# Down projections: high and low parts of the input in one 512-column product

## What was changed

The high and the low part of a step's hidden values get one tile, `h_parts`, with the part as its outer index; `h_hi` and `h_lo` are views of it. In `down` the first two of the three passes, which have the same weights, become one product with 512 moving columns: the high part's 256, then the low part's 256. It writes the whole bank: high by high into the first half, high by low into the second. The third pass, low weights by high input, stays a product of 256 columns into the first half. `gate_up` keeps its three passes. The two halves of a bank are added where the sums are read: `next_x1T` and `finish` each get a second pair of additions on DVE, behind a wait for the first pair, whose result it reads.

```diff
-        h_hi = [sb(f"h_hi{r}", [P, 2, S], F32R) for r in range(2)]
-        h_lo = [sb(f"h_lo{r}", [P, 2, S], F32R) for r in range(2)]
+        h_parts = [sb(f"h_parts{r}", [P, 2, 2, S], F32R) for r in range(2)]
+        h_hi = [t[:, 0] for t in h_parts]
+        h_lo = [t[:, 1] for t in h_parts]
...
                         in1=xT[:, dc, :], op0=ALU.add, op1=ALU.add)
+                ins.then_inc(s_x1_first, 1)
+                dve.wait_ge(s_x1_first, s + 1)
+                for dc in range(DC):
+                    ins = nc.vector.tensor_tensor(x1T[:, dc, :], sum0_ps[dc][:, S:2 * S], x1T[:, dc, :], ALU.add)
                 ins.then_inc(s_x1T, 1)
...
                     ins = nc.vector.tensor_tensor(total[:, dc, :], out_ps[dc][:, 0:S], total[:, dc, :], ALU.add)
+                ins.then_inc(s_total_first, 1)
+                dve.wait_ge(s_total_first, b + 1)
+                for dc in range(DC):
+                    ins = nc.vector.tensor_tensor(total[:, dc, :], out_ps[dc][:, S:2 * S], total[:, dc, :], ALU.add)
                 ins.then_inc(s_free, 1)
...
+            def two_products(ps, w, h, first, last):
+
+
+                nc.tensor.matmul(ps[:, :].rearrange("p (a s) -> p a s", a=2), w[0], h, start=first, stop=False)
+                return nc.tensor.matmul(ps[:, 0:S], w[1], h[:, 0, :], start=False, stop=last)
...
-                            ins = three_passes(out_ps[dc][:, 0:S],
+                            ins = two_products(out_ps[dc],
                                                (w_hi[place][DOWN][:, at:at + P], w_lo[place][DOWN][:, at:at + P]),
-                                               (h_hi[r][:, c, :], h_lo[r][:, c, :]),
+                                               h_parts[r][:, :, c, :],
                                                first and c == 0, last and c == 1)
```

More of the change, by code:

```diff
@@ L201, in bass_cond_two_layer_kernel @@
         s_h_lo_c0 = sem("last_hidden_chunk0_lo_ready")
+        s_x1_first = sem("x1T_first_halves_added")
         s_x1T = sem("x1T_ready")
@@ L207, in bass_cond_two_layer_kernel @@
         s_res = sem("residual_kept")
+        s_total_first = sem("out_first_halves_added")
         s_y = sem("y_ready")
@@ L794, in down @@
                             col = slice(dc * P, (dc + 1) * P)
-                            ins = three_passes(sum0_ps[dc][:, 0:S],
+                            ins = two_products(sum0_ps[dc],
                                                (down0_hi[:, hc, col], down0_lo[:, hc, col]),
-                                               (h_hi[r][:, c, :], h_lo[r][:, c, :]),
+                                               h_parts[r][:, :, c, :],
                                                hc == 0, hc == HC - 1)
```

## What the kernel has to compute

```python
# first layer: one expert per sample, H = 512
up = jnp.einsum('bsd,bhd->bsh', x, wu) + bu[:, None, :]
gate = jnp.einsum('bsd,bhd->bsh', x, wg) + bg[:, None, :]
hidden = jax.nn.silu(up) * gate
out = jnp.einsum('bsh,bdh->bsd', hidden, wd) + bd[:, None, :]
...
# second layer: shared expert plus two routed ones, I = 1024
g = jnp.einsum('bsh,hi->bsi', x, gate_w)
u = jnp.einsum('bsh,hi->bsi', x, up_w)
return jnp.einsum('bsi,ih->bsh', jax.nn.gelu(g, approximate=True) * u, down_w)
...
x = x + _L0_cond_ref(x, cond_8, ...)
x = x + _L1_cond_ref(x, cond_8, ...)
```

## Baseline

| what | value |
| --- | --- |
| median of 3 runs | 998.9 us (998.85 to 999.32) |
| span of the profiled execution, first to last instruction | 997.0 us |
| the runs' median less that span | 1.9 us |
| PE busy | 979.3 us, 98% of the span, 8124 products |
| DVE busy | 716.9 us, 72% |
| ACT busy | 597.8 us, 60% |
| POOL busy | 22.2 us, 2% |
| DMA | 137.61 MB moved, mean 138 GB/s |

### Profiler output for the unedited kernel

One profiled execution on the slowest core, in us unless ns is written; L12 is line 12 of the kernel. 1 busy time (PEld: TensorE's weight loads), 2 busy tenths in 40 slices (PEclk: granted clock), 3 DMA queues, 4 the chain that ended last, 5 costly groups with the idle time before them and its releaser, 6 DMA issues.

```text
span 997.0 us, 22275 instructions
## 1 busy us (share of the span) xinstructions
PE 979.3 (98%) x8124; PEld 977.7 (98%) x8124; DVE 716.9 (72%) x1044; ACT 597.8 (60%) x890; POOL 22.2 (2%) x22
## 2 busy tenths in 40 slices
PE   6899999999999999999999999999999999999997
PEld 6899999999999999999999999999999999999997
DVE  6876778667687776867667686776777668676663
ACT  6664666656566564665646656565665646666452
POOL 4300000000000000000000000000000000000000
PEclk9999999999999999999999999999999999999999
DMA  9973553635446354543635536354453645432320
GB/s 234 242 190 117 137 168 102 172 105 141 153 135 160 101 152 136 155 150 105 166 117 137 168 107 168 108 141 150 138 157 106 152 131 158 147 109 91 117 85 12
DMA packets 190893, 137.61 MB, mean 138 GB/s; under 512 B 106840, under 2 KB 157088, under 8 KB 190880
## 3 DMA queue, kind: packets, MB, share of 16 engines
q1 hardware_dynamic: 190592, 137.40, 48.8%
q0 software_dynamic: 288, 0.04, 0.0%
HBM read 133.21 MB, written 4.19 MB: 138 GB/s over the span
## 4 chain that ended last, share of the span: by engine, by line
PE 97%; DVE 1%; issue 1%; ACT 0%; DMA 0%; DVEq 0%; ACTq 0%
PE gate_ps L767 11%; PE gate_ps L769 11%; PE up_ps L769 11%; PE up_ps L768 11%; PE up_ps L767 11%; PE gate_ps L768 11%; PE out_ps L767 9%; PE out_ps L769 9%; PE out_ps L768 9%; PE sum_ps L767 2%; PE sum_ps L769 1%; PE sum_ps L768 1%; PE sum_ps L830 1%; DVE h_lo L604 0%; PE up_ps L845 0%
## 5 line engine op out<-in xcount | busy, mean ns | idle before, releaser
L449 ACT ACTIVATE h_hi<-hidden 128x512 fp32r<-128x512 f32 x208 | 131.7, 633 | 191.4 <-PE out_ps L769 74.0
L767 PE MATMUL gate_ps<-x_hi,w_hi_gate 128*128 128x256 f32 x768 | 217.5, 283 | 3.0 <-DVE x_lo L636 1.7
L767 PE MATMUL out_ps<-h_hi,w_hi_down 128*128 128x256 f32 x768 | 217.4, 283 | 1.4 <-DVE h_lo L618 1.4
L769 PE MATMUL gate_ps<-x_hi,w_lo_gate 128*128 128x256 f32 x768 | 217.3, 283 | 0.0
L767 PE MATMUL up_ps<-x_hi,w_hi_up 128*128 128x256 f32 x768 | 217.3, 283 | 0.0
L768 PE MATMUL up_ps<-x_lo,w_hi_up 128*128 128x256 f32 x768 | 217.3, 283 | 0.0
L769 PE MATMUL up_ps<-x_hi,w_lo_up 128*128 128x256 f32 x768 | 217.3, 283 | 0.0
L768 PE MATMUL out_ps<-h_lo,w_hi_down 128*128 128x256 f32 x768 | 217.3, 283 | 0.0
L768 PE MATMUL gate_ps<-x_lo,w_hi_gate 128*128 128x256 f32 x768 | 217.3, 283 | 0.0
L769 PE MATMUL out_ps<-h_hi,w_lo_down 128*128 128x256 f32 x768 | 217.3, 283 | 0.0
L441 ACT ACTIVATE act_out<-gate_ps 128x512 f32<-128x512 f32 x176 | 104.0, 591 | 131.9 <-PE up_ps L769 131.4
(11 more groups left out here) (115 smaller groups left out, 1528.5 us busy)
## 6 DMA issues: line engine op xcount, KB each, us to landing
raw_gate<-n_L_cond_skill_gate_dram SPq DMA_DIRECT2D x64, 512.0 KB, 3.9
raw_up<-in_L_cond_skill_up_dram SPq DMA_DIRECT2D x64, 512.0 KB, 3.9
raw_down<-n_L_cond_skill_down_dram SPq DMA_DIRECT2D x64, 512.0 KB, 3.4
up_raw<-in_L_cond_W_up_dram SPq DMA_DIRECT2D x64, 128.0 KB, 2.8
gate_raw<-in_L_cond_W_gate_dram SPq DMA_DIRECT2D x64, 128.0 KB, 3.4
down_raw<-in_L_cond_W_down_dram SPq DMA_DIRECT2D x64, 128.0 KB, 2.5
x_raw<-in_x_dram SPq DMA_DIRECT2D x64, 64.0 KB, 2.3
out_dram<-y SPq DMA_DIRECT2D x64, 64.0 KB, 1.7
```

The lines of the kernel that those rows point to most:

```text
L449: nc.scalar.activation(h_hi[r][:, :, :].rearrange("p a b -> p (a b)"), hidden[:, r, :, :].rearrange("p a b -> p (a b)"), ACT.Copy).then_in ...
L767: nc.tensor.matmul(ps, w[0], m[0], start=first, stop=False)
L769: return nc.tensor.matmul(ps, w[1], m[0], start=False, stop=last)
```

## Measured

The edit saved 0.58% of the run time.

The changed kernel takes 993.63 us (median of 4 runs, 993.57 to 994.09), the kernel before 999.11 beside it (4 runs, 998.85 to 999.60): a ratio of 0.9942, 95% interval 0.9928 to 0.9956. It is faster by 5.5 us, and the forecast was 17.6. The profiled execution has a span of 991.7 us, against 997.0.

What follows compares the result with a forecast made beforehand. The prediction took PE, the matrix engine, as the bound (979.3 of 997.0 us busy). Span 997.0 - 19.2 (groups) + 0.8 (start) + 0.8 (end) = 979.4, plus 1.9 for the runs' median: 981.3 us, range 976 to 991.

Steps and rivals of the forecast that it cites:

- the pitch of the wide product: On PE in `down`: start to start 0.218 us for 512 columns, bounds 0.2133 and 0.240; forecast pitch 0.213 to 0.222, 56%.
- the 22 ns a group: On PE in `down`: a group costs 0.338 us instead of 0.360, 0.022 less, 19.2 us over 880 groups.
- Counts: Groups of three down products on PE: 896 in all, 56 a looped sample; 880 counted as gaining 0.0218 us each.
- The second keeps its form and I leave it at 0.120: On PE in `down`: the group's remaining 256-column product keeps its pitch of 0.120 us.
- a sign of being wrong: On PE: the narrow product behind a wide one no longer takes 0.12 us.
- The pair at the end: Inserted additions on DVE behind the last product, before transpose and stores: not hidden, +0.8 us.
- The start: First x1T on DVE comes later, delaying the multiply PE awaits at 36.57: +0.8 us, bounds 0 and 1.5.
- The boundary: Between samples on DVE: inserted pair's 0.8 us hidden, the next multiply ending about 0.6 us ahead of PE's third step.
- Columns set the pace: Rival on PE: reading 256 columns takes 0.120 us, wide product 0.240, nothing gained, 1000.5 us; 7%.
- Each product keeps its 0.0133: Rival on PE: weight handover cannot overlap, per product; wide pitch 0.2267, group 0.3467, gain 11.7, time 988.8 us; 27%.
- The wide product is slower than two: Rival on PE: two separated blocks and a whole bank make it 0.250 us, loss 10.4, time 1009 us; 4%.
- the multiply at the boundary: Rival on DVE between samples: multiply comes late; at 1.8 us delay 15 boundaries lose 6.6, time 988 us; 3%.

Runs made afterwards that it cites:

- the additions alone: The changed kernel with the wide product split again into two of 256 columns writing the two halves, second pair of additions kept: 999.97 us, ratio 1.0007 to before.
- the parts side by side: The changed kernel with each chunk's high and low part adjacent, so the wide product reads one block of 512 columns: 993.85 us, ratio 0.9948 to before.
- the group of 640 columns: The changed kernel with a wide product of 384 columns, 192 of each part, the last 64 of each left out: 947.33 us.
- the wide product alone: The changed kernel without the third pass (low weights by high input): 912.68 us.
- before with zeros: The kernel before, with zeros as moving side of the second layer's gate and up products and of all down products: 999.34 us.
- the old ends: The changed kernel with three products and no second pair in the first sample's first layer and the whole last sample: 994.70 us, ratio 0.9959 to before.

## Looking back

### Why the prediction was wrong

**The step that failed** is the pitch of the wide product. The prediction said "At 2.4 GHz 256 columns are 256 clocks, 0.1067 us, if a column takes one clock (an estimate); 0.0133 is then something else", concluded that "the load, running beside a product that reads a column per clock, ends slightly later than the columns do", and took 0.218. In its place the runs show that these columns take longer than a clock each (0.4375 to 0.459 ns, by the two laws above, where a clock is 0.4167), and that their distance in memory moves the price:

| columns of the down products | wide, mean | narrow, mean | wide / 512, ns |
| --- | --- | --- | --- |
| fp32r, 8 bytes apart | 0.4515 | 0.228 | 0.88 |
| fp32r, 4 bytes apart (the changed kernel) | 0.235 | 0.117 | 0.459 |
| bf16, 4 bytes apart | 0.228 | 0.113 | 0.445 |
| bf16, 2 bytes apart | 0.218 | 0.109 | 0.426 |

Two pairs in it differ in the distance alone, and in each the farther columns are slower. The bf16 means hold the first wide product of each step; the others take 0.225 and 0.216, 0.44 and 0.42 ns a column. The load is excluded by its floor of 0.106, and a wide product leaves the load beside it twice the time and is no cheaper per column. The blocks, the data and the adding are excluded each by a run of their own. Traffic of the other engines is not it either. In the last `down` of the changed kernel they and the DMA stand still (columns as in the earlier trace rows), and the wide products there still take 0.234, 0.241 and 0.236:

```profile
984.39:985.46 1.07, 1.07 (x8) 0.93 (x6) 0.00 (x0) 0.00 (x0) 0.00 (x0) 1.00 0.00 0
```

Of the 22 ns a group that I meant to win, 8 came. The rest of what I had taken for overhead is in the columns, of which none were left out: 512 of them at 0.4375 to 0.459 ns are 0.224 to 0.235 us, where I had put 0.2133. The text ahead calls the parts' format the one that PE takes at full rate; in the same products it runs at 0.459 ns a column, and packed bf16 at 0.426.

How the rows misled: I read the warm-up's 0.112 as 256 clocks and 5 ns of overhead beside a load. The same number is also 256 units of 0.4375 ns, a price per unit 5% above a clock, and that reading gives 0.224 for 512 and would have forbidden 0.218. The other row said it outright: eight 256-column products at 0.1175 after a stall are 0.459 ns a column, the measured price of the wide product. I had 0.235 from that row as an upper bound and left it there. The lesson is about the reading: a row with only one width cannot divide a pitch into columns and overhead, and I divided it with a clock.

The Trainium skill ("TensorE: Matmul & The Clock Gate", section "Back-to-back issue gap") gives N/2.4 + 2.5 ns. The traces agree for packed two-byte columns, with 216 and 109 ns; for the kernel's 4-byte columns they disagree, with 235 and 117. The Trainium skill ("Advanced Engine Details and Errata", section "SBUF Cachelines") says that at least two accesses to the same 16-byte line are needed to absorb the memory's latency, and that the stride it bears depends on the type. For the moving columns two are not enough: at 8 bytes two share such a line, and a column takes 0.88 ns in place of 0.46; even four to a line are 5 to 10% above a clock. The second agrees: taking every second place costs the two-byte type 4% (0.216 to 0.225) and the four-byte type 92% (0.235 to 0.4515).

**The other terms, by the prediction's steps.**
- *Counts:* 896 groups, 56 in a sample, as predicted. A group gained 0.447 / 56 = 0.008, not 0.0218. That is two parts: the wide product takes 0.235 for 0.240, and the narrow one 0.117 for 0.120.
- *"The second keeps its form and I leave it at 0.120":* off by 0.003, which the prediction had named as a sign of being wrong. Gate and up products kept their 0.120 on average, but they now vary from 0.116 to 0.125, where before all of them kept 0.120.
- *The pair at the end:* +0.8 forecast, +0.79 measured. The run with the additions alone puts both ends at 1.2 by the spans.
- *The start:* +0.8 forecast, 0.26 measured: PE's wait for its third step there is 1.52 for 1.26. The step itself starts at 36.60, against 36.57, but only because the changed kernel's execution came to its first `down` 0.23 earlier. The first line is of the kernel before, the second of the changed one:

```profile
20.77 0.35 PE L767 MATMUL sum_ps<-h_hi,down_hi 128*128 128x256 f32 x1 [1.47 <-DVE h_lo L604]
20.54 0.47 PE L785 MATMUL sum_ps<-h_parts,down_hi 128*128 128x512 f32 x1 [1.51 <-DVE h_parts L607]
```

That moment lies between 20.27 and 21.16 in the sixteen kernels (21.10 with the parts side by side, whose PE has the same work up to there), so the 0.23 is not the change's. The delay of x1T fell for the most part into a slack that I had seen only in part. DVE at the start of the changed kernel:

```profile
25.72 0.88 DVE L630 SCALAR_TENSOR_TENSOR x1T<-sum_ps,bias_down,xT 128x256 f32<-128x256 f32 x2 [1.93 <-PE sum_ps L786]
26.63 0.76 DVE L637 TENSOR_TENSOR x1T<-sum_ps,x1T 128x256 f32<-128x256 f32 x2
28.08 0.85 DVE L643 TENSOR_TENSOR x_lo<-x1T,x_hi 128x512 fp32r<-128x512 f32 x1 [0.70 <-ACT x_hi L470]
```

x_lo takes 0.85 for 1.62: it now starts 0.3 before GpSimd's w_lo_gate ends (26.02 + 2.36 = 28.38) and is held up for less long. That much I had expected; that GpSimd's w_lo_up behind it would be quicker too, I had not:

```profile
26.02 2.36 POOL L401 TENSOR_TENSOR w_lo_gate<-raw_gate,w_hi_gate 128x1024 fp32r<-128x1024 f32 x1
29.07 2.41 POOL L401 TENSOR_TENSOR w_lo_up<-raw_up,w_hi_up 128x1024 fp32r<-128x1024 f32 x1 [0.69 <-ACT w_hi_up L412]
```

It takes 2.41, 0.45 less than in the trace before (2.86 there), which gives back most of the delay ahead of the multiply.
- *The boundary:* hidden, as predicted. DVE and PE there:

```profile
91.16 0.76 DVE L651 TENSOR_TENSOR total<-out_ps,total 128x256 f32<-128x256 f32 x2 [1.01 <-PE out_ps L786]
91.95 0.76 DVE L655 TENSOR_TENSOR total<-out_ps,total 128x256 f32<-128x256 f32 x2
92.85 0.71 DVE L659 STREAM_TRANSPOSE y<-total 128x512 f32<-128x512 f32 x1
...
95.59 0.68 DVE L595 TENSOR_TENSOR hidden<-up_ps,act_out 128x512 f32<-128x512 f32 x1
...
96.72 0.28 PE L778 MATMUL gate_ps<-x_hi,w_hi_gate 128*128 128x256 f32 x1
```

The second pair puts off what follows by 0.79. The multiply ends at 96.27, 0.45 ahead of PE's third step; I had said 0.6, and the quicker PE has used some of it.

**The rivals.** *Columns set the pace* (7%) came nearest in mechanism, with the wrong size: it put 0.240 and 1000.5 us, and the wide product takes 0.235. *Each product keeps its 0.0133* (27%) gave a wide pitch of 0.2267 and 0.3467 a group; the measured 0.352 lies between it and the columns' 0.360. With the full 0.0133 it is refuted by the wide product's 0.235, 0.232 when alone; the group of 640 columns does not tell, since this rival gives 0.1733 + 0.120 = 0.293 there too. Products of packed columns carry some 2.5 ns beyond a clock a column (0.216 and 0.109, against 0.2133 and 0.1067). *The wide product is slower than two* and *the multiply at the boundary* did not happen.

**What stays open.** How the 4-byte columns' pitch divides. With 0.459 ns a column and nothing a product, the 0.235, the 0.117 and the 0.294 come out, but not the 0.120 of before and the 0.232 of the wide product alone. With 0.4375 ns a column and 8 ns a product, the 0.360, 0.352 and 0.232 come out, but 0.296 in place of 0.294, and not the 0.117. By the second law the 8 ns a group are the price of the product left out. By both a column costs more than a clock. Also open is why 256-column fp32r products in a row keep 0.120 exactly when all are alike, and run at 0.1175 after a stall or between wide ones, and why bf16 columns at 4 bytes are 3% quicker than fp32r ones at the same distance; no run told. That the price is one of reading memory is inferred from its dependence on the distance; the memory itself was not measured.

### What to carry to other kernels

Before joining products to save their fixed cost, find out how large it is: compare two widths or more, because a pitch at one width does not say what is columns and what is product. Here three products of 256 4-byte columns cost 0.360 us and the same columns in two products 0.352, while the distance between columns moved the price from 0.43 to 0.88 ns each; so pack the moving side closely, and count columns, not instructions. A short addition on an engine that has slack is free inside the loop and paid in full at the very end.

### What the runs showed that I had not expected

A pitch that sits exactly on one number (0.120 over 4352 gate and up pairs of starts before) need not be the cost of its parts: in the changed kernel the same products spread from 0.116 to 0.125.

PE waits 0.74 us once where the loop is left and the written-out last sample begins. The timeline of the changed kernel there:

```profile
932.99 0.28 PE L779 MATMUL gate_ps<-x_lo,w_hi_gate 128*128 128x256 f32 x1
934.01 0.28 PE L780 MATMUL gate_ps<-x_hi,w_lo_gate 128*128 128x256 f32 x1 [0.74 <-issue]
```

No engine is named as what it waits for. The four kernels with three products throughout (before, before with zeros, the additions alone, packed columns in three products) have no such wait. Of the twelve others, with a wide product, ten have one of 0.5 to 1.8 us, the longest of which helped to make the version with the old ends slower than the changed kernel; the wide product alone and the columns 8 bytes apart have none. A fetch of the code behind the loop would fit. The changed kernel's trace has an instruction transfer of 16,384 bytes (queue 8) from 931.39 to 932.69, and PE's late product starts 1.32 us after its end; in all ten kernels with the wait this distance is 1.27 to 1.43. The six others have such a transfer there too, without a wait, and no run moved it, so that this cause is not shown. From start to start it is 1.02 in place of 0.12, so it took back 0.9 us; joining would be worth 7.4 without it, where it is worth 6.5.
